# Queries and denominators moved ahead of the first value product, and the attention of 64 heads as a loop

**Profile.** How to read it: one execution, slowest core, us unless ns; L and a number is a source line. 1 busy time by engine, 2 the same in 40 slices (tenths; PEclk the granted TensorE clock), 3 DMA queues, 4 the chain that set the end, 5 groups by cost and what they waited for, 6 DMA issues and landing times.

```text
span 1671.6 us, 30316 instructions
## 1 busy us (share of the span) xinstructions
PE 1558.0 (93%) x11936; PEld 716.7 (43%) x11936; DVE 1063.6 (64%) x1582; ACT 950.3 (57%) x1149; POOL 1278.5 (76%) x668
## 2 busy tenths in 40 slices
PE   3899997999699999999999999999999999999998
PEld 2798875666333333333333333333333333333336
DVE  6996555556666666666666665665666666677622
ACT  4000103222377777767767676776777677677762
POOL 5895232111299999988999999899999989989991
PEclk8999998999699999999999999999999999999999
DMA  2101110100111121112111111211021021112000
GB/s 80 40 20 30 40 47 1 29 19 10 23 20 15 16 38 17 15 16 43 17 14 27 26 17 14 42 17 17 15 38 17 14 42 17 17 14 38 14 7 26
DMA packets 61073, 40.31 MB, mean 24 GB/s; under 512 B 28720, under 2 KB 56080, under 8 KB 60944
## 3 DMA queue, kind: packets, MB, share of 16 engines
q1 hardware_dynamic: 60512, 38.30, 12.9%
q10 hardware_dynamic: 432, 0.21, 0.0%
HBM read 25.19 MB, written 4.37 MB: 18 GB/s over the span
## 4 chain that ended last, share of the span: by engine, by line
PE 62%; DVE 22%; DMA 9%; ACT 3%; issue 3%; POOL 1%; SPq 0%; DVEq 0%; ACTq 0%; POOLq 0%
PE ps L1443 20%; DVE cmax L1036 11%; PE ps L1384 9%; PE ps L1430 6%; DMA minus_max<-maxima 5%; DMA maxima<-m 4%; PE ps L1306 3%; DVE osum L1057 3%; PE ps L1256 2%; DVE qlow L1049 2%; PE ps L1198 2%; PE ps L1477 2%; PE ps L1450 2%; PE ps L1463 2%; PE ps L1406 1%
## 5 line engine op out<-in xcount | busy, mean ns | idle before, releaser
L529 POOL TENSOR_TENSOR acc<-acc,pr 128x1024 f32<-128x1024 f32 x382 | 900.2, 2357 | 80.3 <-ACT pr L673 34.9
L1036 DVE TENSOR_REDUCE cmax<-ps 128x1 f32<-128x1024 f32 x512 | 626.5, 1224 | 333.1 <-PE ps L1430 328.6
L673 ACT ACTIVATE pr<-ps 128x1024 f32<-128x1024 f32 x512 | 497.8, 1021 | 221.4 <-PE ps L1406 211.6
L1443 PE MATMUL ps<-pr,vt 128*64 128x512 f32 x2048 | 495.9, 604 | 25.5 <-DVE osum L1057 25.5
L683 ACT ACTIVATE ps<-minus_max 128x1024 f32<-128x1024 f16 x256 | 263.2, 1028 | 96.5 <-DMA minus_max<-maxima 89.7
L1384 PE MATMUL ps<-qhh,khl 64*128 64x512 f16 x1024 | 306.6, 378 | 9.1 <-ACT ps L683 8.7
L1384 PE MATMUL ps<-qhh,klh 64*128 64x512 f16 x1024 | 302.4, 378 | 0.0
L1443 PEld LDWEIGHTS ps<-pr,vt 128*64 128x64 f32 x2048 | 129.6, 136 | 252.2 <-issue 181.1
L1430 PE MATMUL ps<-khh,qhh 64*128 64x512 f16 x1024 | 206.1, 397 | 19.7 <-DVE cmax L1036 19.7
L1384 PE MATMUL ps<-qlow,klh 64*128 64x512 f16 x512 | 193.0, 377 | 0.0
L1384 PE MATMUL ps<-qlow,khl 64*128 64x512 f16 x512 | 193.0, 377 | 0.0
(11 more groups left out here) (182 smaller groups left out, 1870.0 us busy)
## 6 DMA issues: line engine op xcount, KB each, us to landing
minus_max<-maxima SPq DMA_DIRECT2D x64, 128.0 KB, 4.0
share<-inverses SPq DMA_DIRECT2D x14, 512.0 KB, 5.9
qhh<-qhh SPq DMA_DIRECT2D x64, 64.0 KB, 1.9
qlow<-qlow SPq DMA_DIRECT2D x64, 64.0 KB, 1.9
scratch<-ukk SPq DMA_DIRECT2D x32, 96.0 KB, 2.0
sub<-scratch SPq DMA_DIRECT2D x64, 48.0 KB, 1.9
ew<-in_ew SPq DMA_DIRECT2D x24, 128.0 KB, 2.2
x<-in_x SPq DMA_DIRECT2D x4, 256.0 KB, 5.1
```

The source lines that it names most:

```text
L529: nc.gpsimd.tensor_tensor(acc[:, c % 2, :, :], first, pr[:, j, :, :], ALU.add).then_inc(pool_acc, 1)
L673: nc.scalar.activation(pr[:, j, :, :], ps[:, 2 * (j % 2):2 * (j % 2) + 2, :], ACT.Exp).then_inc(p_ready, 1)
L1036: V.tensor_reduce(cmax[:, c % 2, i // 2, i % 2:i % 2 + 1], ps[:, at:at + 2, :].rearrange("p b c -> p (b c)"), AX.X, ALU.max).then_inc(mx_f ...
L1443: last = mm(ps[DK * a:DK * (a + 1), OB, :], vt[:, t, :], pr[:, t // 2, a, :], start=(t < 2), stop=(t >= KT - 2))
```

**Old kernel.**

| what | before |
|---|---|
| median time, us | 1676.24 |
| lowest and highest of 3, us | 1675.81 and 1677.41 |
| the profiled execution, us | 1673.28 |
| its span, us | 1671.6 |
| instructions | 30316 |
| PE busy | 1558.0 us (93%) |
| POOL busy | 1278.5 us (76%) |
| DVE busy | 1063.6 us (64%) |
| ACT busy | 950.3 us (57%) |

**Reference program.**

```python
q = (x @ Wq + bq).reshape(B, S, 16, 64)
k = x @ Wk + bk
v = x @ Wv + bv
scores = jnp.einsum('bshd,btd->bhst', q, k) / np.sqrt(64)
w = jax.nn.softmax(scores, axis=-1)
out = jnp.einsum('bhst,btd->bshd', w, v).reshape(B, S, 16 * 64)
return out @ Wo + bo
```

**Patch.** The attention's heads 8 to 55 were written out one after the other; now they are a hardware loop of three turns of sixteen heads, on every engine. On TensorE the queries of the next two heads (even heads) are made just ahead of the first value product of the head, where before they stood ahead of the last value product of the head before; the denominators of the head before stand at the same place in odd heads, and stay at the head's end in even ones. ScalarE and VectorE take their parts in the new order, and the waits go with them.

```diff
-        def attention(head):
+        def attention(engine, head):
             for c in range(GROUP):
                 head(0, c)
-            for turn in range(NB - 1):
+            with engine.Fori(0, NB - 1) as turn:
                 for c in range(GROUP, GROUP + HEADS):
                     head(turn, c)
             for c in range(GROUP, 2 * GROUP):
...
# ScalarE, head()
                 place_max(turn, c, 3)
-                if c % 2 == 0 and after > 1:
-                    save_query(turn, c + 2)
-                    save_query(turn, c + 3)
                 if c > 0:
                     save_output(turn, c - 1)
                 exp_step(turn, c, 2)
                 exp_step(turn, c, 3)
                 place_max(turn, c, 5)
+                if c % 2 == 0 and after > 1:
+                    save_query(turn, c + 2)
+                    save_query(turn, c + 3)
...
# VectorE, head()
                 if after:
                     pair_max(turn, c + 1, 6)
+                if c % 2 == 1:
+                    add_denominators(turn, c - 1)
                 if c % 2 == 0 and after > 1:
                     low_query(turn, c + 2)
                     low_query(turn, c + 3)
...
-                if c > 0:
+                if c > 0 and c % 2 == 0:
                     add_denominators(turn, c - 1)
...
# TensorE, head()
                 scores_low(turn, c, 1)
                 if after:
                     max_pair(turn, c + 1, 4)
-                if makes:
-                    if c > 1:
-                        pe.wait_ge(den_added, turn * HEADS + c - 1)
-                    make_queries(c + 2, turn + (c + 2) // HEADS)
                 if c > 0:
                     weigh_values(turn, c - 1, QUADS - 1)
...
                 if after:
                     max_pair(turn, c + 1, 6)
+                if makes:
+                    if c >= GROUP and i == 0:
+                        pe.wait_ge(wo_added, group + FREE["wo_added"])
+                    if closing(turn) and i == NB:
+                        pe.wait_ge(xnT_ready, 3 * NB + i - 2)
+                    if c > 1:
+                        pe.wait_ge(den_added, turn * HEADS + c - 1)
+                    make_queries(c + 2, turn + (c + 2) // HEADS)
+                if c % 2 == 1:
+                    if c == 1:
+                        pe.wait_ge(ql_ready, 4)
+                    else:
+                        pe.wait_ge(den_added, turn * HEADS + c - 1)
+                    denominators(turn, c - 1)
                 weigh_values(turn, c, 0)
...
                 weigh_values(turn, c, 2)
-                if makes:
-                    pe.wait_ge(ql_ready, turn * HEADS + c + 4)
-                elif c > 1:
-                    pe.wait_ge(den_added, turn * HEADS + c - 1)
-                elif c == 1:
-                    pe.wait_ge(ql_ready, 4)
-                if closing(turn) and 2 <= i <= NB:
-                    pe.wait_ge(xnT_ready, 3 * NB + i - 1)
-                if c >= GROUP and i == 2 + PAIRS:
-                    pe.wait_ge(ot_ready, group + 1)
-                if c >= GROUP and i == GROUP - 1:
-                    pe.wait_ge(wo_added, group + 1 + FREE["wo_added"])
-                if c > 0:
+                if c > 0 and c % 2 == 0:
+                    if makes:
+                        pe.wait_ge(ql_ready, turn * HEADS + c + 4)
+                    if closing(turn) and 2 <= i <= NB:
+                        pe.wait_ge(xnT_ready, 3 * NB + i - 1)
+                    if c >= GROUP and i == 2 + PAIRS:
+                        pe.wait_ge(ot_ready, group + 1)
                     denominators(turn, c - 1)
```

More of the change, by code:

```diff
@@ L378, in _ @@
                 swap_keys(b, 1)
-            attention(head)
+            attention(sp, head)
             for b in range(NB):
@@ L563, in head @@
                     sum_probabilities(turn, c, range(1, SUMMED + 1))
-            attention(head)
+            attention(pool, head)
             for b in range(NB - 1):
@@ L747, in _ @@
             place_max(0, 0, 1)
-            attention(head)
+            attention(act, head)
             save_output(0, ALL - 1)
@@ L1134, in _ @@
             dve.wait_ge(bo_added, 1)
-            attention(head)
+            attention(dve, head)
             last_group = ALL // GROUP - 1
@@ L1516, in head @@
                         pe.wait_ge(ql_ready, turn * HEADS + c + 4)
-                    pe.wait_ge(den_added, turn * HEADS + c - 1)
+                    pe.wait_ge(den_added, turn * HEADS + c - 1 + c % 2)
                     if i == 2 + PAIRS:
@@ L1584, in _ @@
                 max_pair(0, 1, i)
-            attention(head)
+            attention(pe, head)
             last_group = ALL // GROUP - 1
```

**Predicted.** TensorE is busy 1043.13 of the attention's 1085 us, but the row maxima's way over DMAs holds back gains. About +10 us for head pairs and some -4 us at projections gave +6 us: 1682 us, range 1656 to 1697.

**After the run.** New time over old: 1.0184, so slower.

The changed kernel is slower by 1.84%: 1705.89 us (1701.85 to 1713.6) against 1676.03 us for the kernel before, ratio 1.0184, 95% interval 1.0164 to 1.0205, which is 27 to 34 us. The profiled execution has a span of 1708.1 us against 1671.6 us. The busy times have hardly moved (TensorE's by 4.8 us); the instructions have, by 2388. With the new order written out they number 30323, so all but seven of the 2388 come with the loop.

What follows compares the result with a forecast made beforehand.

Steps and rivals of the forecast that it cites:

- the loop's cost: Attention loop's two jumps back and waits against registers: no more than a few us, estimated from the expert loop.
- The odd head: Denominators overfill the hole before the first value product; row maxima come 0.16 us later, losing about 0.15 us a head.
- The even head: Queries fill the hole, but ScalarE saves them behind its placement, so the row maxima come 0.2 us later.
- The order's sum: Attention heads: 0.35 us for each of some 30 pairs, about +10 us; some -4 us where projections follow; about +6 us.
- the strongest way to the other side: Maxima's DMA leg has slack in most heads; TensorE keeps 0.4 us in each of 64: 26 us, so 1650 us.

**Why the prediction was right and where it was wrong.**

Forecast was 1682 us, slower, with a range up to 1697; measured 1706 us. The direction came out, the size did not.

**The main cause.** The loss of some 30 us has two parts, and the loop is the larger. The old order with the loop alone took 1.0116 of the kernel before (13 to 26 us more); the new order alone, written out, took 1.0059 and, on another chip, 1.0039 (4 to 14 us more). The order's part hangs on one step, that ScalarE saves the queries behind a placement: with those two steps swapped the new order was 31 us quicker, and quicker than the kernel before. In the trace the loop's part sits at its two jumps back: row maxima 27.0 and 27.2 us apart where they had been 18.9 us, 16.4 us in all.

**The step that failed: the loop's cost.** The prediction gave the two jumps and the waits against registers "no more than a few us", and its sum put them at nothing. It took this from the loop over the experts, whose pieces sit 0.02 to 0.4 us apart. With the loop alone it measured 20 us. That precedent does not carry over. In the kernel before, TensorE starts on each expert 17.9 us after the last, whether or not a jump back lies between, as the chain that ended last shows:

```profile
332.09 1.90 PE ps L1306 x16
...
349.94 1.90 PE ps L1306 x16
...
367.80 1.90 PE ps L1306 x16
```

TensorE's products have no wait on "issue" there. A turn of that loop holds some 226 products on TensorE, a turn of the new one some 2000. That the length of the body makes the difference is an inference; no run varied it. In the new loop, after the jump, TensorE stood still 2.85 us, issued a few products, and stood still 2.26 us more, with nothing in the profile that it waited for; in the 17 us around the jump the two instruction queues moved nine packets, against three in the 17 us from 840 us on. In the whole kernel they moved 161 packets in each of the three kernels with the loop and 129 in each one without. VectorE and ScalarE waited for TensorE. Then the granted clock, 1.00 before the pause, was 0.54 from 907 to 913 us, which is mostly the lower level of 1.2 GHz, and eight value products took 3.58 us instead of 1.94 us. Pauses and lowered clock come to the 8.1 us. The pauses are 5.1 us; and the products from 906.48 us to the end of the value products took 6.2 us, where the same ones three heads earlier, from 844.26 us, took 3.3 us without their wait, 2.9 us less. That the pauses are fetches of instructions is inferred from the "issue" and the packets; no run took the fetch away by itself. The Trainium skill, "Runtime: NRT & Kernel Launch", section "Instruction fetch mechanics", says that a taken branch whose target is outside the two pages at hand "forces a DMA fetch of the target page before execution can continue"; this case's trace agrees as far as it goes, with a pause and more packets of instructions at the jump, and puts the pauses at 5.1 us for TensorE. The Trainium skill, "Advanced Engine Details and Errata", section "Control Flow Timing", gives about 51 ns for an unconditional branch and 108 ns for one that compares; by that alone two jumps would be almost free, and the measurement decides.

A smaller part of the loop: the stall of an even head was 0.96 us in the heads written out, even those of the changed kernel itself, and 1.12 us in its turns. Two lines of TensorE's timeline after, one of each:

```profile
577.17 0.41 PE L1432 MATMUL ps<-khh,qhh 64*128 64x512 f16 x2 [0.96 <-DVE cmax L1036]
...
613.58 0.41 PE L1432 MATMUL ps<-khh,qhh 64*128 64x512 f16 x2 [1.12 <-DVE cmax L1036]
```

That is 0.16 us in each of the 24 even heads of the loop, some 4 us. It was only read, and that it comes from waits against registers is an inference.

**The odd head, right.** The prediction had the denominators fill the hole and the gain be waited for again, as the row maxima's way over DRAM (8.1 us from the reduction to the end of the placement) sets the head. With the denominators moved alone the kernel took 1.0011 of the kernel before (0.9993 to 1.0029), with the hole filled in the odd heads. The row maxima of odd heads were then 17.9 us apart on average, as they were on the same chip with the old order in the loop. So the 0.15 us that an odd head was to lose did not show.

**The even head, right in mechanism and about right in size.** The prediction had the queries' 1.05 us leave the stretch ahead of the maxima, and the save behind ScalarE's placement, with the low parts and the maximum behind it, take all of that back and 0.2 us more. Put back to their old place, with the denominators left moved, the row maxima of even heads were 19.3 us apart on average, and 19.5 us with the queries moved as well: the 0.2 us. The trace shows the last maximum ending 4.7 us after TensorE's queries end, with VectorE idle 1.44 us for the save. One thing in the path was not named: the prediction let the late maximum be paid for at the next head's placement, after the DMAs. The traces show TensorE stalled earlier too, ahead of the maximum pair that needs the bank: 27.7 us with the queries moved, 8.3 us with them put back, while the waits for the placement stayed at 31.9 and 31.1 us. The order's sum was forecast as +6 us, and measured as +10 and +7 us. With only those two steps of ScalarE swapped, the new order took 1681.6 us where it had taken 1712.8 us, 31 us less, and was 1.34% faster than the kernel before.

**What was not seen.** The late save was read as the reason why the even head gains nothing. What the order was worth without it was not priced: 31 us, as much as the whole loss. It is about the 1.05 us of the queries, kept in some 30 even heads: with ScalarE's save ahead of its placement their row maxima are 18.6 us apart on average, with the save behind it 19.5 us. The prediction put the strongest way to the other side in the slack of the maxima's DMA way, 0.4 us in every head and 26 us in all. Filling the odd heads' holes by itself gave none of it. With the save ahead of the placement the new order was 22 us quicker than the kernel before, but its odd heads were no shorter than without that swap (17.9 us), and TensorE still waited 31.4 us for the placement.

**What to carry to other kernels.**

A step that leaves the critical stretch helps only if its consumers, on every engine, keep their place in the queue ahead of what is critical: when a product is moved on one engine, follow its result through the queues of the others, and try the save both sides of its neighbour. A short loop around a long body is not free: each jump back over sixteen heads cost some 8 us here, as two pauses and as the lowered clock behind them, while the jumps of a loop with a body about a ninth as long, in the same kernel, cost no pause; two long ones are a per cent of a kernel of 1.7 ms. A gap on the busiest engine is worth filling only when that engine sets the pace there; filling 0.4 us in each of the odd heads bought nothing here, where the row maxima go through DRAM and back between two heads.

**What the runs showed of the hardware.**

- The same kernel took 1676.03, 1682.14 and 1703.43 us in three sets of runs. The median time of the DMA that brings the maxima back was 4.0 us on the pages of both kernels in the first, 4.1 us on the pages of both kernels in the second, and 4.3 or 4.4 us on those of the four kernels in the third. If it lay in the way of each of the 64 heads, 0.3 us would be 19 us of the 27 us between the first and the third, an estimate from these rows. That the DMA is the cause of the difference wasn't tested, and there is no profile of the kernel before in the second and the third.
- A jump back over sixteen heads pauses TensorE twice, 1.8 to 3.3 us each time, with a few products between (four pauses, 10.5 to 11.3 us, in each of the three kernels with the loop). The granted clock was 0.61, 0.50 and 0.75 in the three stretches of 3 us from 905 to 914 us, behind the first jump of the changed kernel, and 1.00 on either side.
- In the kernel before, the loop over the experts, with some 226 products on TensorE in a turn, jumps back without a pause of its products: the experts follow at 17.9 us throughout.
